# Causal attention with a planned order: all head groups of a query chunk in a row, and PE, VectorE and GpSimd ordered by a pass through the dependences in the source

## What was changed

`ORDER` becomes chunk 0 to 7 with all four head groups of each chunk in a row, so that the output projection of a chunk comes as soon as its four groups are done, and the results of finished pairs need `ON_PLACES` places (four) in place of ten. `plan()` gives way to the class `Plan`, which runs through the dependences of the whole stage with assumed durations (`Weights`) when the kernel is built, and records a static order: which units, which pairs of scores and which pieces of weighting PE has one after the other, and after which unit VectorE, GpSimd and the DMA queue have their other duties. Scores are issued by pairs in neighbouring matmuls, each pair waiting for the exponential two before it. A weighting of more than 256 columns is issued in two halves, which can lie apart. Units may run ahead of the scores by as many items as there are places for queries (8). When both could be fed, PE feeds the engine, ScalarE or VectorE, that would run dry first. The amounts of work of each kind stay as they were, but for the two halves of the weighting.

```diff
-ORDER = [(qc, g) for qc in range(NCH) for g in (0, 1)] + [(qc, g) for qc in range(NCH - 1, -1, -1) for g in (2, 3)]
+ORDER = [(qc, g) for qc in range(NCH) for g in range(NG)]
 N_ITEMS = len(ORDER)
 N_PAIRS = N_ITEMS // 2
 STEPS = [NT * (qc + 1) for qc, _ in ORDER]
 START = [sum(STEPS[:n]) for n in range(N_ITEMS + 1)]
 N_STEPS = START[-1]
-LEAD = 4
-LAG = 2
 PROBS = 4
-FIXED = 112
 Q_SLOTS = 8
 Q_LOAD = DMA * 6
 Q_USE = Q_LOAD + DMA * 4
+SCORE_BANKS = 3
+UNIT_SLOTS = 2
+REST_SLOTS = 2
...
+FIRST = {p: next(o for o in range(N_PAIRS) if pair_chunk(o) == pair_chunk(p))
+         for p in range(N_PAIRS)}
+OUTS = [p for p in range(N_PAIRS) if FIRST[p] != p]
+
+
+def on_slots():
+
+    place, reader, open_places, count = {}, {}, [], 0
+    for p in range(N_PAIRS):
+        usable = [x for x in open_places if x[1] <= p - 2]
+        if usable:
+            open_places.remove(usable[0])
+            place[p], reader[p] = usable[0]
+        else:
+            place[p], reader[p] = count, None
+            count += 1
+        if p in OUTS:
+            open_places += [(place[FIRST[p]], p), (place[p], p)]
+    return place, reader, count
+
+
+ON_PLACE, ON_READER, ON_PLACES = on_slots()
...
+class Weights:
+
+    notice = 90
+    score_latency = 175
+    score_column = 0.417
+    row = 7
+    mask = 300
+    weigh_switch = 100
+    weigh_start = 130
+    exp_start, exp_column, exp_least = 100, 0.85, 220
+    max_start, max_column = 115, 1.04
+    split, rows = 1900, 3000
+    take, invert, put = 710, 250, 710
+    select, normalise = 650, 620
+    add, project = 420, 1000
+    queries, rest = 9000, 8000
+    spare = 600
...
+            u, unit_at = None, NEVER
+            if projections and max(projections[0][0], rested.get(projections[0][1][1], NEVER)) <= now:
+                u = projections[0][1]
+                unit_at = max(now, at(read, len(made) - UNIT_SLOTS), rested.get(u[1], NEVER))
+            elif passes:
+                u = passes[0]
+                unit_at = max(now, at(read, len(made) - UNIT_SLOTS), queries.get(u[0], NEVER))
+            elif projections:
+                u = projections[0][1]
+                unit_at = max(now, projections[0][0], at(read, len(made) - UNIT_SLOTS), rested.get(u[1], NEVER))
+            score_at = NEVER
+            if pair < 2 * N_STEPS:
+                score_at = max(now, at(exped, 2 * pair + 1 - SCORE_BANKS), rows.get(steps[pair // 2][0], NEVER))
+            weigh_at, piece, whole = NEVER, 0.0, 0
+            if step < N_STEPS and step < pair // 2:
+                n, pos = steps[step]
+                weigh_at = max(now, selected.get(step, NEVER) if pos < NT else at(exped, step * J + J - 1))
+                if pos == 0 and n:
+                    weigh_at = max(weigh_at, taken.get(n - 1, NEVER))
+                whole = width[step]
+                pieces = 2 if whole > 2 * P else 1
+                piece = W.weigh_switch * in_row_tiles + W.weigh_start + 4 * W.score_column * whole / pieces
+
+
+            act_dry, dve_dry = free["act"], free["dve"]
+            for e in range(len(exped), len(scored)):
+                act_dry = max(act_dry, scored[e] + W.notice) + exp_time(e // J)
+            for k in range(len(read), len(made)):
+                dve_dry = max(dve_dry, made[k] + W.notice) + read_time(self.units[k])
+            if score_at <= now and unit_at <= now:
+                score_first = act_dry <= dve_dry
+            else:
+                score_first = score_at <= unit_at
+            feed_at = score_at if score_first else unit_at
+            behind = pair // 2 - step
+            weigh = weigh_at < NEVER and (
+                behind >= PROBS or (weigh_at <= feed_at and behind >= PROBS - 1) or
+                (weigh_at < feed_at and weigh_at + piece <= max(act_dry - W.spare if score_at < NEVER else 0, feed_at)))
+            work = []
+            if weigh:
+                work.append((weigh_at, 0, "weigh", None))
+            elif feed_at < NEVER:
+                work.append((feed_at, 0, "score" if score_first else "unit", None))
...
+                if pair == 2 * START[m - Q_SLOTS + 1] and m < N_ITEMS:
+                    queries[m] = begin + W.queries
+                    self.queries_at.setdefault(max(len(read) - 1, 0), []).append(m)
...
+                    self.normalise_at.setdefault(sum(pos < NT for _, pos in steps[:len(exped) // J]), []).append(n)
+                    if n % 2:
+                        duties.append((free["pool"] + W.notice, 2, "put", n // 2))
+                elif kind == "put":
+                    free["dve"] = begin + W.put
+                    self.sums_at.setdefault(len(read) - 1, []).append((kind, n))
+                    put[n] = free["dve"] + W.notice
+                    if n in OUTS:
+                        projections += [(free["dve"] + W.notice, (None, n, t, None)) for t in range(NT)]
...
-        on = sb("on", [P, NCH + 2, CH])
+        on = sb("on", [P, ON_PLACES, CH])
...
-            def score(n, pos, j):
+            def scores(n, pos, r):
                 qc, g = ORDER[n]
                 kc, i, q0 = step_at(n, pos)
-                e = (START[n] + pos) * J + j
-                wait(pe, exp_done, e - 2)
-                mm(s2[:, e % 3, q0:CH], k_at(SM, j % 2, 2 * g + j // 2, kc * CH + i * P, P),
-                   q_at(SM, j % 2, n, j // 2, q0, CH - q0), start=True, stop=True).then_inc(s2_ready, 1)
-
-            def weigh(n, pos):
+                e = (START[n] + pos) * J + 2 * r
+                wait(pe, exp_done, e + 2 - SCORE_BANKS)
+                for par in range(2):
+                    mm(s2[:, (e + par) % SCORE_BANKS, q0:CH], k_at(SM, par, 2 * g + r, kc * CH + i * P, P),
+                       q_at(SM, par, n, r, q0, CH - q0), start=True, stop=True).then_inc(s2_ready, 1)
+
+            def weigh(mu, a, b):
+                n = next(n for n in range(N_ITEMS) if START[n] <= mu < START[n + 1])
                 _, g = ORDER[n]
-                mu = START[n] + pos
+                pos = mu - START[n]
                 kc, i, q0 = step_at(n, pos)
-                if pos < NT:
-                    pe.wait_ge(mask_done, n * NT + pos + 1)
-                else:
-                    pe.wait_ge(exp_done, (mu + 1) * J)
-                if pos == 0:
-                    wait(pe, acc_read, n)
+                if a == q0:
+                    if pos < NT:
+                        pe.wait_ge(mask_done, n * NT + pos + 1)
+                    else:
+                        pe.wait_ge(exp_done, (mu + 1) * J)
+                    if pos == 0:
+                        wait(pe, acc_read, n)
+
                 for j in range(J):
-                    last = mm(acc[32 * j:32 * j + VW, q0:CH], v_sb[:, kc * NT + i, g * J + j, :],
-                              probs[:, mu % PROBS, j, q0:CH], start=(pos == 0), stop=(pos == STEPS[n] - 1),
-                              tile_position=(0, 32 * j))
-                last.then_inc(av_done, 1)
+                    last = mm(acc[32 * j:32 * j + VW, a:b], v_sb[:, kc * NT + i, g * J + j, :],
+                              probs[:, mu % PROBS, j, a:b], start=(pos == 0 and a == q0),
+                              stop=(pos == STEPS[n] - 1 and b == CH), tile_position=(0, 32 * j))
+                if b == CH:
+                    last.then_inc(av_done, 1)
 
             pe.wait_ge(kept.const_in, DMA * 3)
             pe.wait_ge(kept.sel_in, DMA * 2)
             pe.wait_ge(acc_clear, 1)
             k = 0
-            for u in EARLY:
-                unit(k, u)
-                k += 1
-            behind = []
-            for n in range(N_ITEMS):
-                pe.wait_ge(q_in[n % Q_SLOTS], (n // Q_SLOTS + 1) * Q_USE)
-                for pos in range(STEPS[n]):
-                    units = AT[START[n] + pos]
-                    half = (len(units) + 1) // 2
-                    score(n, pos, 0)
-                    score(n, pos, 1)
-                    for u in units[:half]:
-                        unit(k, u)
-                        k += 1
-                    score(n, pos, 2)
-                    for u in units[half:]:
-                        unit(k, u)
-                        k += 1
-                    score(n, pos, 3)
-
-                    behind.append((n, pos))
-                    if pos != LAG:
-                        for step in behind[:-LAG]:
-                            weigh(*step)
-                        behind = behind[-LAG:]
-            for step in behind:
-                weigh(*step)
-            for u in AT[N_STEPS]:
-                unit(k, u)
-                k += 1
+            for h in range(2 * N_STEPS + 1):
+                for piece in PLAN.before[h]:
+                    if piece:
+                        weigh(*piece)
+                        continue
+                    u = UNITS[k]
+                    if u[0] is None:
+                        project(k, u[1], u[2])
+                    else:
+                        maxima(k, *u)
```

(254 more changed lines are left out.)

32 lines of the change are left out of this document (13 added, 19 removed).

## The computation

```python
x = L0_attn_x                       # (1, 4096, 256) float32
xn = _layernorm(x, axis=-1)
# attention: 16 heads of 16 dimensions, causal
q, k, v = jnp.split(xn @ w_qkv, 3, axis=-1)     # each split into heads
scores = jnp.einsum('bhqd,bhkd->bhqk', q, k) * 0.25
scores = jnp.where(causal, scores, -jnp.inf)
weights = jax.nn.softmax(scores, axis=-1)
attn = jnp.einsum('bhqk,bhkd->bhqd', weights, v)     # heads joined again
attn = attn @ w_out
# feed-forward: one of 8 experts, chosen by a loss from the means of xn and xn * xn
base = xn @ base_W.T + base_b
h = relu(xn @ down_W[idx] + down_b[idx])
y = (h @ up_W[idx] + up_b[idx]) @ conv_W[idx].T + conv_b[idx]
return x + attn + base + y
```

## The kernel as it stood

| | before |
|---|---|
| median of 3 runs | 1751.99 us (1751.37 to 1753.41) |
| profiled execution, its own time | 1758.19 us |
| its span | 1756.5 us |
| granted TensorE clock, mean | 0.955 |
| PE busy | 1606.3 us (91%) |
| DVE (VectorE) busy | 1423.9 us (81%) |
| ACT (ScalarE) busy | 1180.9 us (67%) |
| POOL (GpSimd) busy | 101.7 us (6%) |
| chain of waits by engine | PE 62%, DVE 22%, issue 3%, ACT 3% |

### One profiled run, no edit

The page is one execution under the profiler, slowest core; times in us unless marked ns, Lnnn a source line. Parts: engine busy times, 40 slices in busy tenths (PEclk is TensorE's granted clock), DMA queues, the critical chain, the costliest instruction groups (busy, mean ns, idle before and its releaser), DMA issues.

```text
span 1756.5 us, 27783 instructions
## 1 busy us (share of the span) xinstructions
PE 1606.3 (91%) x10418; PEld 481.1 (27%) x10418; DVE 1423.9 (81%) x1733; ACT 1180.9 (67%) x2448; POOL 101.7 (6%) x165
## 2 busy tenths in 40 slices
PE   5899788898988988999999999999999999999998
PEld 3556322121222222221222222222222222222223
DVE  6433778888998989999999998889789788787673
ACT  4430146575776767877788787877787777777674
POOL 0000011000000000000000000000000000000111
PEclk9999658897999999999999999999999999999999
DMA  4896100000000000000000000000000000000001
GB/s 133 185 211 154 49 10 10 6 6 5 6 6 1 6 5 1 6 5 1 6 1 6 1 5 6 1 5 1 18 18 1 18 18 9 22 6 25 14 16 46
DMA packets 50831, 46.13 MB, mean 26 GB/s; under 512 B 8454, under 2 KB 50312, under 8 KB 50696
## 3 DMA queue, kind: packets, MB, share of 16 engines
q1 hardware_dynamic: 49466, 43.22, 9.7%
q10 hardware_dynamic: 1234, 1.13, 0.2%
HBM read 27.28 MB, written 16.78 MB: 25 GB/s over the span
## 4 chain that ended last, share of the span: by engine, by line
PE 62%; DVE 22%; issue 3%; ACT 3%; POOL 0%; POOLq 0%; ACTq 0%
PE acc L762 25%; PE s L748 20%; DVE maxes L850 18%; PE s L720 12%; PE s L724 3%; ACT probs L814 3%; PE s L733 2%; DVE mrows L880 1%; DVE o_t L886 1%; DVE on L899 1%; DVE negmax L871 0%; DVE mparts L874 0%; DVE mparts L873 0%; DVE l_rec L890 0%; POOL probs L832 0%
## 5 line engine op out<-in xcount | busy, mean ns | idle before, releaser
L814 ACT ACTIVATE probs<-s 128x512 f32<-128x512 f32 (+3 forms) x2304 | 1124.9, 566 | 432.4 <-PE s L748 430.2
L850 DVE TENSOR_REDUCE maxes<-s 128x2 f32<-128x1024 f32 (+3 forms) x1152 | 1251.4, 1127 | 189.1 <-PE s L724 88.4
L748 PE MATMUL s<-q_st,k_st 50*128 50x512 f16 (+3 forms) x2304 | 651.3, 377 | 30.3 <-ACT probs L814 16.3
L762 PE MATMUL acc<-probs,v_sb 128*17 128x512 f32 (+3 forms) x4608 | 580.3, 582 | 0.0
L720 PE MATMUL s<-k_st,q_st 48*128 48x512 f16 (+3 forms) x2304 | 453.2, 377 | 83.6 <-DVE maxes L850 77.2
L748 PEld LDWEIGHTS s<-q_st,k_st 50*128 50x128 f16 x2304 | 168.4, 94 | 684.0 <-ACT probs L814 544.9
L720 PEld LDWEIGHTS s<-k_st,q_st 48*128 48x128 f16 x2304 | 135.7, 95 | 256.7 <-issue 243.5
L832 POOL TENSOR_SCALAR_AFFINE_SELECT probs<-probs 128x512 f32<-128x512 f32 x128 | 81.6, 637 | 1641.6 <-ACT probs L814 1641.2
L762 PEld LDWEIGHTS acc<-probs,v_sb 128*17 128x17 f32 x4608 | 80.8, 96 | 163.4 <-issue 128.7
L724 PE MATMUL s<-mask,ident_b 128*128 128x128 bf16 x512 | 77.3, 236 | 0.0
L558 PE MATMUL qk_ps<-xnT,wqkv 128*128 128x512 f32 x128 | 62.5, 642 | 7.4 <-DVE stage L495 7.4
(11 more groups left out here) (80 smaller groups left out, 311.3 us busy)
## 6 DMA issues: line engine op xcount, KB each, us to landing
x_sb<-in_x SPq DMA_DIRECT2D x16, 512.0 KB, 4.6
qk_parts<-stage SPq DMA_DIRECT2D x32, 256.0 KB, 2.9
k_st<-qk_parts SPq DMA_DIRECT2D x48, 128.0 KB, 5.1
q_st<-qk_parts SPq DMA_DIRECT2D x192, 32.0 KB
rest_scratch<-x_sb SPq DMA_DIRECT2D x8, 512.0 KB, 3.0
rest<-rest_scratch SPq DMA_DIRECT2D x8, 512.0 KB, 4.0
out<-rest SPq DMA_DIRECT2D x32, 128.0 KB, 1.7
q_st<-mrows SPq DMA_DIRECT2D x128, 2.0 KB
```

The costliest lines, as they stand in the source:

```text
L748: mm(s2[:, e % 3, q0:CH], k_at(SM, j % 2, 2 * g + j // 2, kc * CH + i * P, P), q_at(SM, j % 2, n, j // 2, q0, CH - q0), start=True, stop=T ...
L762: last = mm(acc[32 * j:32 * j + VW, q0:CH], v_sb[:, kc * NT + i, g * J + j, :], probs[:, mu % PROBS, j, q0:CH], start=(pos == 0), stop=(po ...
L814: nc.scalar.activation(probs[:, mu % PROBS, j, q0:CH], s2[:, e % 3, q0:CH], ACT.Exp, scale=scale).then_inc(exp_done, 1)
L850: v.tensor_reduce(out=dst, in_=s1[:, slot:slot + 2, 0:n], axis=AX.X, op=ALU.max).then_inc(s1_read, 1)
```

## Measured

New time over old: 1.0565, so slower.

| | before | after |
|---|---|---|
| median of 4 runs | 1752.7 us | 1852.4 us (1848.3 to 1853.7) |
| ratio to before | | 1.0565 (95% interval 1.0545 to 1.0585) |
| span of the profiled execution | 1756.5 us | 1852.0 us |
| granted TensorE clock, mean | 0.955 | 0.886 |
| DVE busy | 1423.9 us (81%) | 1402.1 us (76%) |

The change made the kernel 5.65% slower.

The account below looks back on a forecast made before the run. It took VectorE as the bound: from 430 us on 1136 / 0.93 = 1222 us plus a 71 us tail, 1293 against 1326, a gain of 33 us, with a few us either way before; predicted 1718 us, 1670 to 1765.

Parts of the forecast that it names:

- In the middle a step is bound by VectorE at about 2.43 us, and pairing the scores lets PE keep under that: Middle of the attention stage: two reductions, 2 x 1.216 us, set the step; with paired scores PE's time stays under VectorE's.
- VectorE will be 93% busy from 430 us until its units are used up: From 430 us on: units run ahead whenever they can, so VectorE stays at about 93%, 1136 / 0.93 = 1222 us.
- VectorE's work from 430 us on will be 1136 us: From 430 us to the end: the change removes no VectorE work, 1136 us busy of the 1326 before.
- Before 430 us, a few us either way: Start of the kernel: little change expected, since TensorE's clock is low there (0.85) and small items come bunched.
- The tail costs 71 us: After the last unit: 32 steps' exponentials, 66 us, plus about 5 us for split, maxima and last result.
- The strongest way to the other side: VectorE reaches only 88% with the tail on top, 1788 us: From 430 us on: fixed order fits real durations badly, 1136 / 0.88 + 71 = 1362 us; chance of slower 0.23.

## Looking back

### Why the prediction was wrong

The forecast was 1718 us, faster than before's 1752; measured were 1852 us, 5.65% slower, outside the range of 1670 to 1765 us.

**The main cause** is two losses that the new program adds, together 181 us, against 79 us that its way of planning gains. The first is the start of each item, where the scores wait for the row maxima. The plan assumed 3.0 us from the split of the maxima to the first score; the trace has 6.6 us, because six loads of queries (2.6 us) stand in front of the four transfers of the maxima (2.7 us) in the DMA queue. Without such loads, at the last item, it is 3.8 us, still more than assumed. PE, bound to its fixed order, then stands some 4 us with nothing to do, and from the end of that wait the granted clock is 0.50 for about 10 us. With the assumed time set to 7.0 us, which also put the query loads behind the maxima, the kernel took 1762.5 us, 90 us less; with only the maxima moved ahead of the query loads, 1783.6 us, 69 us less. The second is the order. With the item order of before and the rest of the change kept the kernel took 1723.4 us, 129 us less; 55 us of that is the tail (90.0 us after VectorE's last unit against 34.8), and by estimate some 40 us are work that VectorE has not done by 430 us (82 reductions of 1024 columns against 126). With both taken away it took 1671.4 us. So the rest of the change gains 79 us on before's 1750.8 (the kernel before, measured beside this one); on top of it the new item order costs 91 us (1762.5 - 1671.4) and the short assumed wait another 90 (1852.4 - 1762.5). The two interact: in the old order the short wait costs 52 us (1723.4 - 1671.4), and with the short wait the new order costs 129.

Point by point:

- *In the middle a step is bound by VectorE at about 2.43 us, and pairing the scores lets PE keep under that.* Right that PE keeps up, wrong in the bound. Inside an item the changed kernel does a step in 2.27 us at full clock, where before needed 2.44. VectorE's two reductions do not need 2.43, then: back to back they come every 1.12 to 1.14 us, and the kernel before waited 0.83 us for PE ahead of one of them. Halved weightings did no harm there: 1.13 us for each half with its pair of scores and its unit.
- *VectorE will be 93% busy from 430 us until its units are used up.* This step failed. It was 1154.7 us busy of the 1332 from 430 to 1762 us, 86.7%. The forecast took the 93% of the kernel before's middle, where the next item's maxima are ready four steps ahead, and gave it to a plan that was free to make them ready at the last moment. The assumed time of 3000 ns stood in the diff and the lead of four steps in the old program; neither was compared with the queue. At 93% the same work would have taken 1242 us, so this is 90 us of the miss. With 7.0 us assumed the share was 1120.4 of 1241.5 us, 90.2%.
- *VectorE's work from 430 us on will be 1136 us.* It was 1160.6 (1154.7 and 5.9 in the tail), which adds 20 us at 93%.
- *Before 430 us, a few us either way.* This step failed as well. VectorE was busy 241.6 us by then, before 287.9, and had reduced 82 tiles of 1024 columns against 135. The granted clock was 0.60 from 200 to 250 us, 0.65 to 300 and 0.73 to 400, where before had 0.57, 0.78 and 0.90. The item order is the larger part of this, as 126 tiles were reduced by 430 us with the old order alone put back. Only part of the arrears shows in the 1160.6 us, as VectorE's whole busy time fell from 1423.9 to 1402.1 us with more reductions back to back.
- *The tail costs 71 us.* The mechanism was right and the size too small: 90.0 us. From VectorE's last reduction to the last item's first exponential it is 6 us, its exponentials ran at 2.2 us a step (102 of them in 56.5 us), not 2.06, and behind the last weighting the result, four projections and their stores take 10.6 us.
- The terms join: 1242 + 90 + 90 = 1422 us from 430 us on, the measured length, against 1293 forecast. Of the 129 us between them 90 are the share of VectorE, 20 its work and 19 the tail.
- *The strongest way to the other side: VectorE reaches only 88% with the tail on top, 1788 us.* That was the right road, at 23%, and too short: 86.7%, a longer tail and more work left at 430 us.

Of the clock the rows show this. A mean of 0.886 between the two levels is 2 x (1 - 0.886) x 1852 = 422 us at 1.2 GHz, against 2 x (1 - 0.955) x 1756.5 = 158 us before. From 430 us on PE waited 18 times for maxima ahead of a first score, and 13 of these scores ran at the lower clock, 0.61 us recorded for the pair instead of 0.39. Around the wait shown PE had 1.6 of 5 us busy. The Trainium skill, "TensorE: Matmul & The Clock Gate", section "HAM oscillation — how this bites in real kernels", describes a matmul kernel that loses its clock at every DMA wait and starts each round slow; this trace agrees at 13 of the 18 waits, one round being an item, with about 10 us at 0.50 from the end of the wait of 3.9 us. For such a kernel the same section advises to restructure the loop so that PE need not wait for a DMA in every round. A filling of the wait with 14 unneeded matmuls per item did not help here: 1912.1 us, clock 0.885, although PE was busy 3.35 of 4 us. With useful work in the wait, units and weightings, in the kernel with 7.0 us assumed, the clock stayed at 1.00 from 835 to 845 us around such a start. How the 90 us of the first cause divide between waiting (the first scores' waits fell from 67.5 to 1.9 us) and slow clock is not shown further.

### What to carry to other kernels

A fixed order made from assumed durations is as good as its worst one: compare each assumed time, above all that of transfers through a shared queue, with the trace from the producer's end to the consumer's start, and look at what stands in front of them in the queue. When one engine must finish an item before another may begin it, the last item's second half stands alone, so end with small items. And measure a change of order and a new way of planning apart, since here the one hid 79 us that the other gained.

### What the runs showed of the hardware

In the kernel with 14 added matmuls at each item's start the granted clock fell to half although PE was busy in 3.35 of 4 us, with matmuls on 48 rows; it fell while they were running. Why is open.

Reductions of 1024 columns are recorded at 1.216 us each, yet back to back they come more often. In the kernel with 7.0 us assumed, VectorE's timeline has

```profile
844.02 36.82 DVE L1024 TENSOR_REDUCE maxes<-s 128x2 f32<-128x1024 f32 x33
```

which is 1.12 us each, so the mean of the records overstates by 9% the time that VectorE needs for one. Units also began later in each kernel with all groups in a row (first reduction at 194.1 us in the changed kernel, 193.4 to 197.5 in the others) than in those with the old order (183.1 to 185.7); the reason is open.
